# Weight product ahead of the first half's y, with the row term as a column of y

### Which function is being tuned?

```python
hi_t = h @ W1_w[:HID] + emb @ W1_w[HID:] + W1_b      # HID = 384, 64 nodes per graph
hj_t = h @ W2_w[:HID] + emb @ W2_w[HID:] + W2_b
relevance = sum(hi_t * hj_t, axis=-1)                # per pair of nodes
A = softmax(where(adj, relevance, -1e9), axis=2)
h_syn = relu((A @ h) @ gcn_w + gcn_b)
out = layernorm(x + h_syn @ Wo_w + Wo_b)
```

### What does the change do?

The weight product comes first on TensorE, then y of the first half with 386 columns instead of 384 (the row column behind gcn_w and a zero one), then z of the first half by chunks. `row_to_all`, `row_bc`, `row_col` and `row_sum` are gone, and both halves take the row term from column 384 of `y_sb`. z of the first half uses `col_ps`, z of the second `row_ps`. ScalarE issues the transfers of w2 and gcn_w; SyncE issues w2e_emb, w1, w1e_emb and then x. The warm-ups are 10 instead of 8. GpSimd adds the bias to all eight tiles of x after the first half's attention.

```diff
-WARM_UPS = 8
+WARM_UPS = 10
...
-        z_ps = (row_ps[:, 1:TILES, :], col_ps)
+        z_ps = (col_ps, row_ps[:, 1:TILES, :])
...
-            for k in range(KC):
-                sp.dma_start(gcn_sb[:, k, :], gcn_w[:, k, :]).then_inc(gcn_in[k], 16)
-                sp.dma_start(xT_sb[0][:, k, :], xT[0, :, k, :]).then_inc(x0_in[k], 16)
             sp.dma_start(w2e_emb_sb[:], w2e_emb).then_inc(w2e_emb_in, 16)
             for e in range(KC):
-                sp.dma_start(w2T_sb[:, e, 0:HID], w21T[:, e, 0, :]).then_inc(w2_in[e], 16)
                 sp.dma_start(w1T_sb[:, e, :], w21T[:, e, 1, :]).then_inc(w1_in[e], 16)
             sp.dma_start(w1e_emb_sb[:], w1e_emb).then_inc(w1e_emb_in, 16)
+            for k in range(KC):
+                sp.dma_start(xT_sb[0][:, k, :], xT[0, :, k, :]).then_inc(x0_in[k], 16)
...
+            act.dma_start(w2T_sb[:, 0, 0:HID], w21T[:, 0, 0, :]).then_inc(w2_in[0], 16)
             act.wait_ge(ones_ready, 1)
             nc.scalar.activation(act_warm[:], ones[:, 0:1], ACT.Exp).then_inc(act_warmed, 1)
+            for e in range(1, KC):
+                act.dma_start(w2T_sb[:, e, 0:HID], w21T[:, e, 0, :]).then_inc(w2_in[e], 16)
+            for k in range(KC):
+                act.dma_start(gcn_sb[:, k, :], gcn_w[:, k, :]).then_inc(gcn_in[k], 16)
...
+            for e in range(KC):
+                w1_part(e)
             for k in range(KC):
                 act.wait_ge(gcn_in[k], 16)
                 nc.scalar.activation(gcn_hi[:, k, 0:HID], gcn_sb[:, k, :], ACT.Identity).then_inc(gcn_hi_ready, 1)
                 act.wait_ge(x0_in[k], 16)
                 nc.scalar.activation(xT_hi[0][:, k, :], xT_sb[0][:, k, :], ACT.Identity).then_inc(x_hi_ready, 1)
...
+            act.wait_ge(row_lo_ready, 1)
             for c in range(KC):
-                act.wait_ge(m_ps_done, c + 1)
                 nc.scalar.activation(m_hi[:, c, :], m_ps[:, c, 0:HID], ACT.Identity).then_inc(m_hi_ready, 1)
...
+            x0_low(0)
+            x0_low(1)
+
+            dve.wait_ge(m_ps_done, KC)
+            nc.vector.tensor_copy(gcn_hi[:, :, HID:HID + 1], m_ps[:, :, HID:HID + 1]).then_inc(row_hi_ready, 1)
+            dve.wait_ge(row_hi_ready, 1)
+            nc.vector.tensor_tensor(gcn_lo[:, :, HID:HID + 1], m_ps[:, :, HID:HID + 1],
+                                    gcn_hi[:, :, HID:HID + 1].bitcast(F32), ALU.subtract).then_inc(row_lo_ready, 1)
+            x0_low(2)
...
-            for t in range(TILES):
-                if t == 0:
-                    dve.wait_ge(w2c1_ready, KC)
-                else:
-                    dve.wait_ge(row_sum_ready, t)
-                nc.vector.scalar_tensor_tensor(out=products[:], in0=row_bc_ps, scalar=1.0, in1=xb[0][:, t, :], op0=ALU.mult,
-                                               op1=ALU.mult, accum_out=row_sum[:, t:t + 1]).then_inc(row_sum_ready, 1)
             dve.wait_ge(c12_sum_done, 1)
...
             def y_by_chunk(g):
 
+                pe.wait_ge(pad_zeroed, 3)
+                pe.wait_ge(row_lo_ready, 1)
...
-            y_by_chunk(0)
...
-            z_by_rows(0)
-            row_to_all()
+            y_by_chunk(0)
+            z_chunk(0, 0)
             constant_term()
-
-            pe.wait_ge(row_bc_ready, 1)
+            z_chunk(0, 1)
+            z_chunk(0, 2)
             z_chunk(1, 0)
             pe.wait_ge(c1c2_ready, 1)
             types_to_row()
             rel_part(0)
```

More of the change, by code:

```diff
@@ L89, in adj_resnorm_kernel @@
         gcn_lo = sb("gcn_lo", [P, KC, YW], F32R)
-        row_col = sb("row_col", [P, KC, 1])
         wo_hi = sb("wo_hi", [P, KC, HID], F32R)
@@ L105, in adj_resnorm_kernel @@
         w2n_sb = normed[-1][:, 0:KC, :]
-        row_bc = normed[0][:, 0, :].rearrange("p (k n) -> p k n", n=P)
         products = sb("products", [P, HID])
@@ L114, in adj_resnorm_kernel @@
         row_term = sb("row_term", [P, TILES])
-        row_sum = sb("row_sum", [P, TILES])
         neg_mask = sb("neg_mask", [P, GROUPS, TILES, NODES])
@@ L162, in adj_resnorm_kernel @@
         m_ps = col_ps[:, :, 0:YW]
-        z_ps = (row_ps[:, 1:TILES, :], col_ps)
-        row_bc_ps = row_ps[:, 0, 0:HID]
+        z_ps = (col_ps, row_ps[:, 1:TILES, :])
         c1_row_ps = att_ps[:].rearrange("p t n -> p (t n)")[:, 0:HID]
@@ L198, in adj_resnorm_kernel @@
         pad_zeroed = sem("pad_zeroed")
-        row_col_ready = sem("row_col_ready")
         row_hi_ready, row_lo_ready = sem("row_hi_ready"), sem("row_lo_ready")
@@ L207, in adj_resnorm_kernel @@
         y_done, y_ready = sem("y_done"), sem("y_ready")
-        row_bc_ready, row_bc_done, row_sum_ready = sem("row_bc_ready"), sem("row_bc_done"), sem("row_sum_ready")
         row_ready = sem("row_ready")
@@ L334, in _ @@
             nc.gpsimd.memset(attnT[:], 0.0).then_inc(first_attnT_zeroed, 1)
+            for e in range(KC):
+                pool.wait_ge(w2_hi_ready, e + 1)
+                nc.gpsimd.tensor_tensor(w2T_lo[:, e, :], w2T_sb[:, e, :], w2T_hi[:, e, :].bitcast(F32),
+                                        ALU.subtract).then_inc(w2_lo_ready, 1)
             for k in range(KC):
@@ L338, in _ @@
                                         ALU.subtract).then_inc(gcn_lo_ready, 1)
[L340 to L344, removed]
             for c in range(KC):
@@ L356, in bias_tile @@
                 nc.gpsimd.tensor_tensor(xb[g][:, t, :], xb[g][:, t, :], wo_b_sb[:], ALU.add).then_inc(xb_ready, 1)
-            for t in range(TILES):
-                pool.wait_ge(row_sum_ready, t + 1)
-                bias_tile(0, t)
             pool.wait_ge(attn_ready, 2)
-            pool.wait_ge(xn_in[1], 16)
-            for t in range(TILES):
-                bias_tile(1, t)
+            for g in range(GROUPS):
+                pool.wait_ge(xn_in[g], 16)
+                for t in range(TILES):
+                    bias_tile(g, t)
             for n in range(GROUPS * TILES):
@@ L399, in y_tile @@
                 act.wait_ge(y_done, TILES * g + t + 1)
-                columns = HID if g == 0 else YW
-                nc.scalar.activation(y_sb[g][:, t, 0:columns], row_ps[:, t, 0:columns], ACT.Identity).then_inc(y_ready, 1)
+                nc.scalar.activation(y_sb[g][:, t, :], row_ps[:, t, 0:YW], ACT.Identity).then_inc(y_ready, 1)
+            for e in range(KC):
+                w1_part(e)
             for k in range(KC):
@@ L420, in _ @@
                 nc.scalar.activation(xT_hi[1][:, c, :], xT_sb[1][:, c, :], ACT.Identity).then_inc(x_hi_ready, 1)
+            for t in range(TILES):
+                y_tile(0, t)
             act.wait_ge(wo_in, 16)
@@ L506, in _ @@
                 nc.vector.memset(padded[:, :, HID + 1:YW], 0.0).then_inc(pad_zeroed, 1)
[L507 to L510, removed]
             dve.wait_ge(w2e_emb_in, 16)
@@ L527, in _, with x0_low @@
             nc.vector.tensor_copy(emb1[:], w1e_emb_sb[:, HID:HID + 1].to_broadcast([DEP, P])).then_inc(emb1_ready, 1)
+            def x0_low(k):
+                dve.wait_ge(x_hi_ready, k + 1)
+                nc.vector.tensor_tensor(xT_lo[0][:, k, :], xT_sb[0][:, k, :], xT_hi[0][:, k, :].bitcast(F32),
+                                        ALU.subtract).then_inc(x_lo_ready[0], 1)
+            x0_low(0)
[6 more added lines that the diff above has]
+            x0_low(2)
             for c in range(KC):
@@ L532, in _ @@
                                         ALU.subtract).then_inc(m_lo_ready, 1)
[L533 to L540, removed]
             dve.wait_ge(c1_row_done, 1)
@@ L556, in _ @@
                                                op0=ALU.mult, op1=ALU.mult, accum_out=w2c1[:, c:c + 1]).then_inc(w2c1_ready, 1)
-            dve.wait_ge(row_bc_done, 1)
-            dve.wait_ge(xn_in[0], 16)
-            for t in range(TILES):
-                if t == 0:
-                    dve.wait_ge(w2c1_ready, KC)
-                else:
-                    dve.wait_ge(row_sum_ready, t)
-                nc.vector.scalar_tensor_tensor(out=products[:], in0=row_bc_ps, scalar=1.0, in1=xb[0][:, t, :], op0=ALU.mult,
-                                               op1=ALU.mult, accum_out=row_sum[:, t:t + 1]).then_inc(row_sum_ready, 1)
             dve.wait_ge(c12_sum_done, 1)
@@ L601, in row_part @@
             def row_part(g):
[L603 to L609, removed]
+                dve.wait_ge(y_ready, TILES * (g + 1))
+                nc.vector.tensor_scalar(row_term[:], y_sb[g][:, :, HID:HID + 1].rearrange("p t o -> p (t o)"), c1c2[:, 0:1],
+                                        None, ALU.add).then_inc(row_ready, 1)
                 dve.wait_ge(row_ready, g + 1)
@@ L809, in y_by_chunk @@
                         o = slice(t * P, (t + 1) * P)
-                        nc.tensor.matmul(row_ps[:, t, 0:HID], xT_hi[g][:, k, o], gcn_hi[:, k, 0:HID], start=(k == 0), stop=False)
+                        nc.tensor.matmul(row_ps[:, t, 0:YW], xT_hi[g][:, k, o], gcn_hi[:, k, :], start=(k == 0), stop=False)
                     pe.wait_ge(x_lo_ready[g], k + 1)
@@ L813, in y_by_chunk @@
```

(18 more changed lines are left out.)

### What did one profiled run look like?

One profiled execution on the slowest core, in us unless ns is written; L12 is line 12 of the kernel. 1 busy time (PEld: TensorE's weight loads), 2 busy tenths in 40 slices (PEclk: granted clock), 3 DMA queues, 4 the chain that ended last, 5 costly groups with the idle time before them and its releaser, 6 DMA issues.

```text
span 71.5 us, 1159 instructions; the slowest of 8 cores (70.0 to 71.5 us)
## 1 busy us (share of the span) xinstructions
PE 61.7 (86%) x401; PEld 57.4 (80%) x401; DVE 43.1 (60%) x121; ACT 31.1 (43%) x64; POOL 29.1 (41%) x41
## 2 busy tenths in 40 slices
PE   4977999999999999969999999999999999990000
PEld 4957999999978889739889999989999999980000
DVE  1003164594499842999559419439797696998500
ACT  5242840690696009330463368420703379347000
POOL 5350464354049991893009920000007380266400
PEclk9999999988888888999999999999999999999955
DMA  0998998999999810000000000000000000714550
GB/s 0 238 139 256 306 253 276 328 362 305 351 314 289 307 82 0 0 5 0 0 0 0 9 0 0 0 0 0 5 0 9 0 0 0 277 62 168 202 181 13
DMA packets 4390, 8.47 MB, mean 118 GB/s; under 512 B 605, under 2 KB 3358, under 8 KB 4382
## 3 DMA queue, kind: packets, MB, share of 16 engines
q1 hardware_dynamic: 4382, 8.36, 38.0%
HBM read 6.79 MB, written 1.57 MB: 117 GB/s over the span
## 4 chain that ended last, share of the span: by engine, by line
PE 76%; DMA 5%; POOL 3%; issue 3%; ACT 3%; DVE 2%; SPq 1%; POOLq 0%
PE col_ps L912 7%; PE row_ps L791 6%; PE row_ps L792 6%; PE row_ps L793 6%; DMA xT_sb<-in_xT_dram 5%; PE att_ps L892 5%; PE col_ps L791 4%; PE row_ps L810 4%; PE col_ps L792 4%; PE col_ps L793 4%; PE row_ps L814 4%; PE row_ps L818 4%; PE row_ps L856 3%; PE row_ps L860 3%; PE row_ps L855 3%
## 5 line engine op out<-in xcount | busy, mean ns | idle before, releaser
L373 POOL TENSOR_TENSOR rstd<-var_eps,minus_half 128x1 f32<-128x1 f32 x8 | 4.6, 583 | 17.9 <-DVE var_eps L668 17.9
L356 POOL TENSOR_TENSOR xb<-xb,wo_b_sb 128x384 f32<-128x384 f32 x8 | 7.8, 1005 | 6.7 <-DVE attn L588 4.8
L509 DVE TENSOR_TENSOR xT_lo<-xT_sb,xT_hi 128x512 fp32r<-128x512 f32 x3 | 2.2, 729 | 7.6 <-ACT xT_hi L407 7.6
L912 PE MATMUL col_ps<-attnT,y_sb 128*128 128x128 f32 x48 | 5.7, 275 | 0.0
L912 PEld LDWEIGHTS col_ps<-attnT,y_sb 128*128 128x128 f32 x48 | 5.6, 192 | 0.0
L653 DVE TENSOR_TENSOR res<-row_ps,xb 128x384 f32<-128x384 f32 x8 | 4.4, 554 | 1.9 <-PE row_ps L793 1.1
L450 ACT ACTIVATE h_sb<-col_ps,gcn_b_sb 128x512 f32<-128x512 f32 x6 | 4.1, 688 | 3.1 <-PE col_ps L912 3.1
L434 ACT ACTIVATE expd<-masked,neg_max 128x64 f32<-128x64 f32 x8 | 2.7, 338 | 6.1 <-DVE neg_max L577 6.1
L348 POOL TENSOR_TENSOR xT_lo<-xT_sb,xT_hi 128x512 fp32r<-128x512 f32 x3 | 3.8, 1294 | 3.7 <-ACT xT_hi L420 3.7
L401 ACT ACTIVATE y_sb<-row_ps 128x384 f32<-128x384 f32 (+1 forms) x8 | 3.7, 487 | 3.4 <-PE row_ps L793 3.4
L459 ACT ACTIVATE normed<-res,shift,rstd 128x384 f32<-128x384 f32 x6 | 4.0, 701 | 2.5 <-POOL shift L378 2.5
(11 more groups left out here) (122 smaller groups left out, 171.6 us busy)
## 6 DMA issues: line engine op xcount, KB each, us to landing
xb<-in_xn_dram SPq DMA_DIRECT2D x2, 768.0 KB, 12.4
out_dram<-normed SPq DMA_DIRECT2D x8, 192.0 KB, 2.1
xT_sb<-in_xT_dram SPq DMA_DIRECT2D x3, 256.0 KB, 5.9
xT_sb<-in_xT_dram SPq DMA_DIRECT2D x1, 768.0 KB, 9.2
gcn_sb<-in_gcn_w_dram SPq DMA_DIRECT2D x3, 192.0 KB, 5.5
w2T_sb<-in_w21T_dram SPq DMA_DIRECT2D x3, 192.0 KB, 7.9
w1T_sb<-in_w21T_dram SPq DMA_DIRECT2D x3, 192.0 KB, 7.9
normed<-in_w2n_dram SPq DMA_DIRECT2D x1, 576.0 KB, 7.9
```

What stands on the lines that cost most here:

```text
L356: nc.gpsimd.tensor_tensor(xb[g][:, t, :], xb[g][:, t, :], wo_b_sb[:], ALU.add).then_inc(xb_ready, 1)
L373: nc.gpsimd.tensor_tensor(rstd[:, t:t + 1], var_eps[:, t:t + 1], minus_half[:, t:t + 1], ALU.pow).then_inc(rstd_ready, 1)
L912: mm = nc.tensor.matmul(col_ps[:, c, o], y_sb[g][:, t, c * P:(c + 1) * P], attnT[:, o], start=True, stop=True)
```

### How fast was the old version?

| | |
|---|---|
| median of 3 runs | 74.24 us (74.12 to 74.59) |
| profiled execution, span of its slowest core (core 1) | 71.5 us |
| spans of all cores in it | 70.0 to 71.5 us |
| PE busy | 61.7 us (86%) |
| DVE busy | 43.1 us (60%) |
| ACT busy | 31.1 us (43%) |
| POOL busy | 29.1 us (41%) |
| DMA | 8.47 MB, mean 118 GB/s |

### Faster or slower?

Slower: a run takes 1.2% more time than it did.

| | before | after |
|---|---|---|
| median of 6 runs each | 74.25 us | 75.14 us |
| ratio | | 1.012, 95% interval 1.0074 to 1.0166 |
| span of the slowest core in the profile | 71.5 us (core 1) | 72.9 us (core 5; all: 70.7 to 72.9) |
| PE busy | 61.7 us | 60.3 us |
| DVE busy | 43.1 us | 40.8 us |

The change made the kernel 0.9 us slower, although TensorE and VectorE are busy for less time. These are lines of the page of the kernel after: engine totals, and the chain that ended last by engine.

A forecast was written before the change was run, and what follows sets the result against it. The prediction took TensorE to bound the kernel where the change acts. Its terms, 1.45 + 1.0 - 0.8, gave about 1.6 us less, so 72.6 us, with a range of 71.5 to 74.1 us.

The forecast's parts named there:

- removing the row spreading and the row sums takes 1.45 us off the chain: TensorE's chain: spreading of 0.80 us and wait of 0.68 us before the types' small product go; y's extra columns cost 0.03.
- waits for data in the new front cost 0.8 us: Front: full DMA engines, x sharing them with the weights, and y waiting for the extra column's split lose 0.8 us.
- the column's split would mostly hide behind the 0.79 us product for the constant row: Before y: splitting the extra column, behind two x splits on VectorE, should mostly overlap TensorE's 0.79 us constant row product.
- ten warm-ups would close the idle time ahead of the product on every core: Start of TensorE: ten warm-ups end near 5.8 us and close the idle time ahead of the weight product.
- about 1 us would come back from the half-speed start: Front of the slowest cores: four y matmuls took 1.62 us at the start, 0.71 us warm; about 1 us returns.
- The way to the other side: Front: late weights and x make TensorE stand 3 us or more and cool down; 75.0 us; slower by over 1%: 0.09.

### Why was the prediction wrong?

**The outcome and its main cause.** The forecast was 72.6 us, in a range of 71.5 to 74.1, with a chance of 0.75 for faster. Measured were 75.14 us against 74.25, ratio 1.012. The main cause is the order in which VectorE splits: the two tiny operations that make the extra column of the weight product fit for y stood behind the split of the second chunk of x, and so behind that chunk's transfer. TensorE stood 1.16 to 2.28 us for it on every core. With the column's split alone moved ahead of the splits of x the kernel took 73.94 us, 1.20 us less, that wait was gone on every core, and z of the first half started at 20.6 us instead of 22.4.

**That removing the row spreading and the row sums takes 1.45 us off the chain: right in kind, a little small.** The kernel before without them (with the first half's row term left out and GpSimd's bias additions moved behind the attention as in the change) took 72.44 us against 74.23, 1.79 us less. The gain exists; it was paid away earlier in the kernel.

**That waits for data in the new front cost 0.8 us: wrong, and this is the step that failed.** TensorE's idle time between 4 and 22 us rose from 1.2 to 3.9 us, median of the cores, by 2.7 us. Two things were mis-sized. First, the forecast said that the column's split would mostly hide behind the 0.79 us product for the constant row. It had itself named the two x splits ahead of it, but never asked when the second of them could run. Its x chunk was now issued behind all weights, and ScalarE began to split it at 14.04 us on the slowest core, 0.7 us after the weight product was done. The operations that were to hide last 0.31 us together and ended 2.4 us after the weight product. Second, the forecast counted the idle time ahead of the weight product as closed, which the next paragraph takes up.

**That ten warm-ups would close the idle time ahead of the product on every core: wrong.** They ended between 5.2 and 5.7 us, but the product started at 6.8 us, median, on four cores only after 7.2 us: the split of the first chunk of w1 began at 6.1 us. The later chunks of w2 came at the same time on the second queue. With w2's later chunks and gcn_w taken off that queue and issued in the order of need (and the column's split first), the first w1 split began at 5.0 us, the product at 5.7 us and z at 19.9 us; the kernel took 0.981 of the kernel before in that series. In the same series a kernel with the transfers as in the change began that split at 6.6 us and the product at 7.2 us. With gcn_w alone moved the product still started at 7.2 us, so it should be w2's chunks that compete with the first step; they were not moved alone. The Trainium skill says in "DMA: Bandwidth & Descriptors", section "Issuing engines are not separate DMA queues", that transfers started on several engines run on the same 16 DMA engines and interleave, and that this saves only the time of issuing. The trace agrees: the DMA share was 1.00 at 289 GB/s in the front after, as it was 1.02 at 285 GB/s before, so a second queue could only change what arrives first.

**That about 1 us would come back from the half-speed start: no net gain.** Four cores of the kernel before ran their first dozen matmuls at the lower of the two speeds (1.2 GHz). After the change only one did so in the product, but three others fell to it in y, after the wait for the column: four matmuls took 1.28 us in their chain instead of 0.71. In that profile these three cores were not the slowest: they began z at 23.4 to 23.8 us and had spans of 71.8 to 72.3 us, while the slowest core, with 72.9 us, began it at 22.2 us. With six more warm-ups in the gap no core ran y slowly, and the ratio to the kernel before was 1.0126. But four cores then ran part of the weight product slowly, so what the slow stretch costs by itself stays open.

**The way to the other side** named in the forecast was 3 us or more of standing in the front through late weights and x, giving 75.0 us. That is nearly what happened, at 3.9 us of idle time and 75.14 us. The chance of 0.09 was far too low for a mechanism of which the parts were in view beforehand: full DMA engines, and a wait in program order behind a transfer.

**The sum, by the runs.** z of the first half starts 2.9 us later. Of this 1.8 us went with the column's split moved ahead (22.4 to 20.6 us), 0.7 us more with the transfers in order (20.6 to 19.9 us, in another series of runs), and 0.4 us is left against the kernel before. What is left was not taken apart. Against the 2.9 us stand the 1.8 us of removed work, which leaves 1.1 us by this sum; 0.9 us was measured.

### What carries over to other kernels?

When a new operand is made late and is tiny, look at what stands ahead of it on its engine, not at how long it takes: an in-order engine makes it wait for the slowest transfer of everything before it. When the first work of TensorE is changed, list for each of its steps the transfers it needs and the splits behind them. On DMA engines that are already full, spreading the issues over two queues doesn't bring more; here it most likely let chunks of later steps compete with the first one, whose split began at 6.1 us instead of 5.0.

### What did the runs show of the hardware that was not expected?

- One and the same kernel took 74.23 us in one series of runs and 72.91 us in a later one, and the granted clock of TensorE differed too. In the first series, but for one execution of 324.63 us, cores 0 to 3 were granted 0.92 to 0.95 on average and took 70.6 to 71.9 us; in the later one, but for one execution of 77.74 us, all cores had 0.96 to 0.99 and took 68.7 to 70.5 us. That the clock is the whole reason is not shown. Kernels of different series are therefore compared by their ratio to it.
- The same two operations of three elements on a partition took 0.88 and 1.21 us in the kernel before, where they read a copy of the column in SBUF, and 0.15 and 0.16 us in the kernel after, where they read it from PSUM. GpSimd was splitting at the time in both kernels, in the kernel after on all eight cores, so its work alone does not make the difference. The operation on the column was never the cost. A kernel that changes only the place it is read from was not tried.
- In the kernel after, a wait of 1.5 us on TensorE was followed on two cores by matmuls at half speed (1.49 us for four instead of 0.87 in the timeline) and on a third, also after 1.5 us, by none; nor did any follow on the core that waited 1.82 us.
